# Edge scatter of a graph layer: four buffers of four chunks instead of two, all source one-hots on VectorE

**Profile.** One profiled execution on the slowest core, in us unless ns is written; L12 is line 12 of the kernel. 1 busy time (PEld: TensorE's weight loads), 2 busy tenths in 40 slices (PEclk: granted clock), 3 DMA queues, 4 the chain that ended last, 5 costly groups with the idle time before them and its releaser, 6 DMA issues.

```text
span 790.7 us, 23111 instructions
## 1 busy us (share of the span) xinstructions
PE 676.8 (86%) x8392; PEld 569.0 (72%) x8393; DVE 563.3 (71%) x1237; ACT 444.2 (56%) x772; POOL 119.8 (15%) x175
## 2 busy tenths in 40 slices
PE   2997999957488999999993499999399999999991
PEld 1456888844378999999983244444288999999981
DVE  4665777653779888898887473435778888887881
ACT  3452666632256777787765332220367888788870
POOL 2000000010000022323214100000000234233333
PEclk9998999979679999999997699999579999999996
DMA  9500110110126889989863830000137889988864
GB/s 305 221 1 3 41 40 0 40 41 1 71 90 241 320 277 338 308 256 325 284 217 68 313 107 1 1 0 1 70 110 239 257 259 271 268 266 262 259 200 86
DMA packets 37779, 127.72 MB, mean 162 GB/s; under 512 B 5441, under 2 KB 6033, under 8 KB 37569
## 3 DMA queue, kind: packets, MB, share of 16 engines
q1 hardware_dynamic: 31712, 119.39, 43.5%
q0 software_dynamic: 3648, 6.23, 5.4%
q10 hardware_dynamic: 2352, 1.23, 0.6%
HBM read 117.85 MB, written 10.03 MB: 162 GB/s over the span
## 4 chain that ended last, share of the span: by engine, by line
PE 64%; DVE 16%; issue 7%; DMA 5%; ACT 3%; POOL 2%; ACTq 1%; DVEq 1%; SPq 0%; POOLq 0%
PE pb L1479 11%; PE pb L1480 11%; PE pb L1481 11%; PE pb L1718 6%; PE pb L1580 5%; DMA r_stage<-in_chunks 4%; PE pb L1749 3%; PE pb L1751 3%; PE pb L1750 3%; DVE r_split L950 3%; PE pb L1578 2%; PE pb L1488 2%; ACT r_split L679 2%; PE pb L1579 1%; DVE r_work L1263 1%
## 5 line engine op out<-in xcount | busy, mean ns | idle before, releaser
L950 DVE SCALAR_TENSOR_TENSOR r_split<-r_stage,r_split 128x1024 f16<-128x1024 f32 (+1 forms) x160 | 230.7, 1443 | 48.8 <-ACT r_split L679 47.1
L679 ACT ACTIVATE r_split<-r_stage 128x1024 f16<-128x1024 f32 (+1 forms) x160 | 197.2, 1236 | 49.4 <-PE pb L1751 32.3
L1479 PE MATMUL pb<-r_work,r_split 128*128 128x160 f16 x864 | 185.1, 235 | 6.8 <-DVE r_work L1339 5.1
L1480 PE MATMUL pb<-r_work,r_split 128*128 128x160 f16 x864 | 185.1, 235 | 0.0
L1481 PE MATMUL pb<-r_work,r_split 128*128 128x160 f16 x864 | 185.0, 235 | 0.0
L1749 PE MATMUL pb<-r_work,r_split 128*128 128x160 f16 x608 | 129.9, 233 | 5.4 <-DVE r_work L1327 2.8
L1751 PE MATMUL pb<-r_work,r_split 128*128 128x160 f16 x608 | 129.9, 233 | 0.0
L1750 PE MATMUL pb<-r_work,r_split 128*128 128x160 f16 x608 | 129.9, 233 | 0.0
L1578 PE MATMUL pb<-r_work 128*128 128x64 f16 x512 | 88.3, 195 | 5.2 <-DVE r_work L1075 3.0
L1479 PEld LDWEIGHTS pb<-r_work,r_split 128*128 128x128 f16 x864 | 85.3, 99 | 8.6 <-issue 6.9
L1580 PE MATMUL pb<-r_work 128*128 128x256 f16 x512 | 90.6, 277 | 0.0
(11 more groups left out here) (284 smaller groups left out, 1289.0 us busy)
## 6 DMA issues: line engine op xcount, KB each, us to landing
r_stage<-in_chunks SPq DMA_DIRECT2D x68, 768.0 KB, 4.5
r_stage<-in_chunks SPq DMA_DIRECT2D x92, 512.0 KB, 4.9
r_gnn<-in_cheb_lin SPq DMA_DIRECT2D x3, 1024.0 KB, 8.6
r_split<-in_cheb_lin SPq DMA_DIRECT2D x3, 1024.0 KB, 11.6
x_dram<-x_sb SPq DMA_DIRECT2D x10, 256.0 KB, 2.6
x_sb<-in_x SPq DMA_DIRECT2D x1, 1024.0 KB, 5.7
r_split<-in_Wq SPq DMA_DIRECT2D x1, 1024.0 KB, 9.5
r_work<-in_attr SPq DMA_DIRECT2D x1, 1024.0 KB, 11.2
```

The source lines that it names most:

```text
L679: nc.scalar.activation(x.hi(c), x.stage(c), ACT.Copy, scale=W_SCALE).then_inc(x.whi, 1)
L950: V.scalar_tensor_tensor(x.lo(c), x.stage(c), W_SCALE, x.hi(c), ALU.mult, ALU.subtract)\
L1479: MM(o, sh, mh, start=start, stop=False)
L1480: MM(o, sh, ml, start=False, stop=False)
```

**Timings so far.**

| what | value |
|---|---|
| time, median of 3 runs (lowest, highest) | 792.26 us (791.27, 792.68) |
| profiled execution: time, span | 792.48 us, 790.7 us |
| busy in the span: PE, DVE, ACT, POOL | 86%, 71%, 56%, 15% |
| scatter stage, first matmul of L1578 to first of L1620 | 67.0 to 162.9 us |

**Reference program.**

```python
x = x + _L0_gnn_ref(_layernorm(x), batch0, edge_index, edge_attr_16, ...)   # attention over 16 nodes, plus edge bias
x = x + _L0_ffn_ref(_layernorm(x)[None], ...)[0]                            # experts
x = x + _L1_gnn_ref(_layernorm(x), edge_index, edge_weight, ...)            # Chebyshev convolution
x = x + _L1_ffn_ref(_layernorm(x)[None], ...)[0]                            # experts
...
eb = edge_attr @ We + be                              # 16384 edges, 8 heads
attn = attn.at[b_idx, loc_src, loc_dst].add(eb)       # attention bias, scattered by edge
...
deg = jax.ops.segment_sum(edge_weight, row, num_segments=n)
dinv = jnp.where(deg > 0, jax.lax.rsqrt(jnp.where(deg > 0, deg, 1.0)), 0.0)
norm_w = -dinv[row] * edge_weight * dinv[col]         # an adjacency matrix, scattered by edge
```

**Modification.**

- Four buffers of four chunks (`NB` = 4) in the same 28 KB, since a windowed target needs 64 columns and not the 512 that were set aside. DVE waits for the group four before, not two before.
- Every source row is built on DVE; `sources`, its two semaphores and its scratch are gone from ACT, and `src_neg` from DVE. PE waits for one semaphore per group.
- The edge bias goes to banks 6 and 7. So the stage no longer needs the scores to have left banks 4 and 5: PE waits for the values alone before it clears the banks, and DVE builds group 0 before the values, group 1 between them, group 2 before it takes the scores, and group 3 after them.
- DVE loads its flag right after the edge bias is ready; PE loads its own before the value matmuls.
- PE's loop unrolls sixteen groups and runs twice.
- The closing matmuls have one column.

```diff
-            for t in range(T):
+            def values(t):
...
-            for t in range(T + 2):
-                MM(pb[t][:, :], zeros[:, :], iota_n[:, :], start=True, stop=False, skip_group_check=True)
-            narrow = pe.value_load(flag_i[0:1, 0:1], min_val=0, max_val=1)
+            totals = [pb[t] for t in range(T)] + [pb[6], pb[7]]
+            for o in totals:
+                MM(o[:, :], zeros[:, :], iota_n[:, :], start=True, stop=False, skip_group_check=True)
...
-            for t in range(T + 2):
-                last = MM(pb[t][:, :], zeros[:, :], iota_n[:, :], start=False, stop=True, skip_group_check=True)
+            for o in totals:
+                last = MM(o[:, 0:1], zeros[:, :], iota_n[:, 0:1], start=False, stop=True, skip_group_check=True)
...
-            def scatter(i, b, windowed, firsts, after=None):
-                pe.wait_ge(hot_ready, i * 2 + (b + 1))
-                pe.wait_ge(hot_act, i * (2 * AC - 1) + (AC + b * (AC - 1)))
+            def scatter(i, b, bufs, c0, hot, hi, lo, ebd_b, firsts=None, after=None):
+                pe.wait_ge(hot_ready, i * bufs + (b + 1))
...
-                turns = 4
+                turns = 8
...
+            def targets(b, at, hot, ebd_b, windowed):
+
+                for c in range(GC):
+                    V.tensor_scalar(hot[:, c, :], iota_n[:, :], src_f[:, at(c, 1)], None, ALU.is_equal)
+                for s in range(2):
+                    last = V.tensor_tensor(ebd_b[:, :, s, :].rearrange("p c (h m two) -> p c h m two", h=H, two=2),
+                                           bc(pairs(dl_hot[:, at(0, GC), :]), 2, H),
+                                           bc(eb_2[s][:, at(0, GC), :, :], 3, GN // 2), ALU.mult)
+                return last
+
+            def near_hots(i, b, free):
...
+                if free:
+                    dve.wait_ge(hot_used, i * NB + (b - NB + 1))
+                V.tensor_tensor(pairs(rel_hot[b % 2]),
+                                bc(iota_n[:, 0:W].rearrange("p (m two) -> p m two", two=2), 1, GC),
+                                bc(rel_2[:, at(0, GC), :], 2, W // 2), ALU.is_equal).then_inc(rel_ready, 1)
+                targets(b, at, src_hot_n[b], ebd_n[b], True)
+                dve.wait_ge(rel_ready, i * NB + (b + 1))
+                for s in range(2):
+                    last = V.tensor_tensor(pairs(dst_n[b][s]), pairs(rel_hot[b % 2]),
+                                           bc(w_2[s][:, at(0, GC), :], 2, W // 2), ALU.mult)
+                last.then_inc(hot_ready, 1)
...
+            def all_near():
+                near_hots(0, 0, False)
+                values(0)
+                values(1)
+                near_hots(0, 1, False)
+                values(2)
+                values(3)
+                near_hots(0, 2, False)
+                take_scores()
+                near_hots(0, 3, False)
+                rounds = C // (NB * GC)
                 for c in range(AHEAD):
...
+                    with dve.Fori(max(1, rounds // AHEAD * c), rounds // AHEAD * (c + 1)) as i:
+                        for b in range(NB):
+                            near_hots(i, b, True)
                     weight_lo(ex[0], 0, c)
```

**Outcome.** Run time went down by 0.8%.

The changed kernel takes 784.71 us (median of four runs, 784.38 to 785.76) beside 791.76 for the kernel before (four runs, 791.24 to 792.68): a ratio of 0.992, 95% interval 0.990 to 0.995. It is faster, as forecast, but by 7 us instead of 12.5, and 0.2 us outside the range. The profiled execution took 785.76 us, with a span of 784.0; so what follows compares it with the 792.48 and 790.7 of before.

What follows compares the result with a forecast made beforehand. TensorE was taken to bound the scatter stage, 95.9 us for 32 groups. Start 4.3 + groups 10.1 + close 1.0 - loop 2.9 = 12.5 us off 792.48 gave 780.0, set against the median 779.8; range 775.5 to 784.5.

Steps and rivals of the forecast that it cites:

- the longer loop: PE's scatter loop of 1,825 instructions: one dear branch back costs 2.34 plus 0.594 us, 2.9 us; 4.4 as bound.
- the fallen clock: Rival: PE's clock falls once, at the start or behind the loop's branch; 2.5 us for one group, 782.3; chance 0.10.
- the dearest branch: Bound for PE's scatter-loop branch back when nothing is hidden: 4.4 us (3.45 + 0.59 and the branch's neighbours).
- The start: Ahead of the scatter stage: first group at 62.7 instead of 66.96 us, a gain of 4.3, at the least 2.6.
- The groups: Scatter stage: PE runs 32 times 2.68 us without stops if DVE keeps ahead, 10.1 us less.
- The register loads: PE's 14 inner loads of window starts: cost 0; as a rival all show, 5.7 us, 785.5; chance 0.06.
- The close: Six closing matmuls of one column instead of 1.48 us: a gain of 1.0 us (0.7 to 1.2).
- that rival: DVE becomes the bound of the scatter stage, above 2.58 us a group; chance 0.04 still faster, 0.03 slower.
- lost later: Rival: the scatter stage ends earlier but the time is lost behind it, 792; chance 0.02.
- code stays at hand: Rival: PE's scatter loop is re-entered without the 2.9 us, 776.9; chance 0.27.

Runs made afterwards that it cites:

- experiment 2: Changed kernel with all 32 groups of PE's scatter loop unrolled in a row, no way back: 776.29 us, ratio 0.983 to the kernel before.
- experiment 7: Changed kernel with 60 more one-column matmuls of zeros behind the clearing ones, so its loop stands 120 instructions further on: 786.63 us, a single run.
- experiment 5: Changed kernel with eight groups in four passes and the old start order (all values and scores before group 0): 781.58 us, ratio 0.989 to the kernel before.
- experiment 1: Changed kernel with PE's scatter loop unrolled eight groups and run four times instead of sixteen and twice: 777.74 us, ratio 0.984 to the kernel before.
- experiment 6: Changed kernel with eight groups in four passes and two buffers instead of four: 785.65 us, ratio 0.995 to the kernel before.
- experiment 9: Changed kernel with eight groups in four passes, four buffers, and ACT building part of the source rows again: 776.73 us, ratio 0.982 to the kernel before.
- experiment 3: Kernel before with only PE's scatter loop unrolled to sixteen groups and run twice: 805.40 us, ratio 1.020 to the kernel before.
- experiment 8: Changed kernel without the low part of the target products in 12 of 16 groups, a loop of 1,441 instructions: 767.16 us, a single run.
- experiment 4: Changed kernel without the low part of the target products in 7 of 16 groups, a loop of 1,601 instructions: 783.65 us, a single run.

**Why the prediction was off.**

**The step that failed** is the longer loop, put at 2.9 us with 4.4 as its bound. Its mechanism was right (the branch back over 1,825 instructions is dear, once, around 106 us), but its size was 7.9: the stage with that branch against the stage without it, 94.9 against 87.0 (experiment 2). Three things were missed.

- The stop itself was 3.89, not 2.34 and 0.59. The 3.66 us of the branch are close to the 3.45 of L449, but the 2.34 taken from behind it is only what TensorE stood after 1.39 us of matmuls that it still had in hand (416.80 to 418.19). Here it had 0.86 in hand, so 2.8 of the branch showed, and behind it 1.1, in which lies the load of the window starts.
- A second stop of 1.86 lay one weight load on. Experiment 7 shows that it goes when the loop stands elsewhere, and the read that starts at 110.3 that it was the next block of code. The prediction looked at the branch alone and not at the code behind it. Its range ended at 784.5, named as the fallen clock with the dearest branch; by its own terms these make 779.8 + 2.5 + 1.5 = 783.8, so nothing in it stood for a second stop.
- The clock fell, for 2.4 us. This was a rival, with 0.10, priced at 2.5: the price was right, the chance too low. Against it stood the matmul at 420.53, at full speed behind 2.34 us; for it the 2.86 us of the earlier trace rows. The stop was above both. Stops of TensorE's weight loads of 2.94 (experiment 5), 3.82, 3.89, 4.83 and 8.55 us were all followed by half clock, and those of up to 1.32 in the stages of experiments 1, 2, 6 and 9 were not. But the one matmul at 420.53 could not rule the rival out. Behind the same branch of the experts, the changed kernel stood for less, 2.20 us, and half clock followed:

```profile
413.98 0.23 PE L1758 MATMUL pb<-r_work,r_split 128*128 128x160 f16 x1 [2.20 <-ACT r_work L754]
```
```profile
414.60:417.80 3.20, 3.20 (x27) 3.20 (x25) 0.00 (x0) 0.00 (x0) 1.62 (x2) 0.50 0.77 93
```

And in experiment 7 it followed sixty one-column matmuls and a stop of only 0.82 us. So the length of the stop alone does not tell; what decides was not tested.

**The other terms held.** The start gained 3.9 of 4.3 us, with an edge bias 0.8 later; the clock was 1.00 from the first group. The groups: 32 times 2.68 is 85.8, and experiment 2 needs 87.0, so 9.0 of the 10.1 were gained where nothing jumps back. The register loads were hidden (TensorE busy 38.00 of 38 us), as put at 0. The close gave 1.2 instead of 1.0. DVE's group of 2.33 left it ahead of TensorE throughout, so that rival is out, and experiment 3 refutes it as the cause of the loss from the other side. Start, stage and close now sum to 3.9 + 1.0 + 1.2 = 6.1 us, by which the softmax starts earlier (158.32 instead of 164.43); the span shrank by 6.7. Nothing was lost later.

**The rival "code stays at hand"** gave 776.9, and the three kernels without the dear branch took 776.3, 776.7 and 777.7. Its price was right; it is the loop's length that decides between it and the forecast.

**Where the length decides.** Branches back over 913 (experiment 1), 1,408 and 1,441 instructions (experiment 8) took 0.25 us or less, over 1,601 and 1,825 4.60 and 3.66. The bound lies between 1,441 and 1,601 in the layouts tried; whether it is a count of instructions or of blocks touched was not told apart. The Trainium skill, "Runtime: NRT & Kernel Launch", section on instruction fetch mechanics, gives TensorE room for 2048 instructions: a loop of 1,601 would fit by that, and was read again all the same. The same section of the Trainium skill says that a taken branch out of the current window of two blocks forces a fetch. The fetch agrees with the 3.66 us and the read inside them; the two blocks do not agree with 0.25 us over 1,441. The price follows the reads in part: one read inside the branch goes with 3.66 and 3.65 us (the changed kernel and experiment 7), two with 6.17 (experiment 3) and, started half a microsecond apart, with 4.60 (experiment 4). Why one layout needs two is open; no experiment varied it alone.

**What each part is worth,** from experiments 1, 2, 5, 6 and 9: the two further buffers about 8 us, the new order at the start about 4, the rows on DVE nothing (beside four buffers), the unrolling to sixteen groups minus 5 to 8. The best kernels run are those of eight groups (777.7), of eight groups with ACT's rows (776.7) and of 32 in a row (776.3), 12.5 to 14.4 us under the kernel before that ran beside each.

**What to carry to other kernels.**

Before a loop is unrolled further, count the engine's instructions in it, weight loads included, and compare with the longest loop whose branch back is cheap in the trace; beyond that unroll fully or not at all. A stop on TensorE can cost more than its own length: here one of 2.20 us did and one of 2.34 did not, and all from 2.86 up did; so add the work behind it at half clock as a rival, and look one block of code further for a second stop. When a producer is fast enough on average and its consumer still stops, give it buffers to build a store before moving its work to another engine.

**What the runs showed of the hardware.**

Straight code of some 3,650 instructions came in time, with no stop above 0.51 us, while a jump back over 1,601 instructions or more left 3.82 to 8.55 us before the next weight load, with reads of code inside. With two buffers and a producer 0.35 us faster than its consumer, a group still took 2.7 to 3.3 us instead of 2.68: a dozen heads of groups stood for about 0.2 us, and the register loads, hidden otherwise, showed as stops of 0.56.
